# Moving four shared tiles behind the last expert, and the widening of expert weights from GpSimd to VectorE

### What does this kernel compute?

```python
_, idx = jax.lax.top_k(scores + bias[None, :], K)          # K = 4 of E = 32
...
h = jax.nn.silu(jnp.einsum('ecd,edi->eci', xe, W1)) * jnp.einsum('ecd,edi->eci', xe, W3)
ye = jnp.einsum('eci,eid->ecd', h, W2)
...
yrows = ye[eid, posc] * gflat[:, None]
out = yrows.reshape(-1, K, D).sum(axis=1)
out = out + jax.nn.silu(X @ sw1.T) * (X @ sw3.T) @ sw2.T
```

### What does the change do?

Only 1 + 11 shared tiles are left among the experts: one first, the others spread over the 16 pairs as the integer division gives (five pairs get none behind them). The last four stand behind the last expert. The widening of the gate and up weights, and that of the shared expert's, is taken from GpSimd and given to VectorE, which does an expert's in the step in which the tile two experts before it has just had its hidden rows formed. What is computed stays the same.

```diff
-    ORDER = [None] + [r for k in range(E1 // 2) for r in (2 * k, 2 * k + 1, None)][:-1]
+    FIRST, REST = 1, 4
+    EARNED = [(k + 1) * (B - FIRST - REST) // (E1 // 2) - k * (B - FIRST - REST) // (E1 // 2) for k in range(E1 // 2)]
+    ORDER = [None] * FIRST + [r for k in range(E1 // 2) for r in [2 * k, 2 * k + 1] + [None] * EARNED[k]] + [None] * REST
+    assert ORDER.count(None) == B
...
         @block.gpsimd
-            def widen(r):
-                if r == EARLY1:
-                    pool.wait_ge(w_loaded, 16 * 3)
-                if r >= U:
-                    pool.wait_ge(gu_ready, TILE_OF[r - U] + 1)
-                pool.tensor_copy(w13[:, r % U], expert(r)[:, 0:2 * D]).then_inc(w13_ready, 1)
...
-            pool.tensor_copy(w13s[:], st.w_early[:, EARLY1, 0:2 * D]).then_inc(w13s_ready, 1)
-            for r in range(U):
-                widen(r)
             for r in range(E1):
-                if r + U < E1:
-                    widen(r + U)
                 send(r)
...
         @block.vector
+            def widen(r):
+                if r == EARLY1:
+                    dve.wait_ge(w_loaded, 16 * 3)
+                if r >= U:
+                    dve.wait_ge(gu_ready, TILE_OF[r - U] + 1)
+                dve.tensor_copy(w13[:, r % U], expert(r)[:, 0:2 * D]).then_inc(w13_ready, 1)
...
+            dve.tensor_copy(w13s[:], st.w_early[:, EARLY1, 0:2 * D]).then_inc(w13s_ready, 1)
             for n in range(-2, TILES):
                 if n + 2 < TILES:
                     low(n + 2)
                 if 0 <= n + 1 < TILES:
                     hidden(n + 1)
+                if n == 0 - (FIRST == 1):
+                    for r in range(U):
+                        widen(r)
+                if n + 1 < TILES and ORDER[n + 1] is not None and ORDER[n + 1] + U < E1:
+                    widen(ORDER[n + 1] + U)
                 if n >= 0 and ORDER[n] is None:
                     add_shared(n)
```

### What does the profiler show before the change?

How to read it: one execution, slowest core, us unless ns; L and a number is a source line. 1 busy time by engine, 2 the same in 40 slices (tenths; PEclk the granted TensorE clock), 3 DMA queues, 4 the chain that set the end, 5 groups by cost and what they waited for, 6 DMA issues and landing times. The chain is left out here.

```text
span 2688.9 us, 52316 instructions
## 1 busy us (share of the span) xinstructions
PE 2433.6 (91%) x18343; PEld 2036.5 (76%) x18343; DVE 1884.3 (70%) x5093; ACT 1138.6 (42%) x2096; POOL 1019.7 (38%) x1426
## 2 busy tenths in 40 slices
PE   3999998899999699999999999997896899996797
PEld 2887787566666499999999999996774566664692
DVE  6999993567677566666766677666774588886464
ACT  2656654455555422222222222222482666653462
POOL 3555554111111165325744255211112145554672
PEclk7999999899999799999999999998998999997899
DMA  3334101323222020003212212104002345320428
GB/s 114 104 118 141 60 1 24 84 71 117 71 71 53 33 87 32 31 28 119 74 34 68 77 31 72 35 28 139 31 1 59 84 115 132 84 73 2 139 86 318
DMA packets 164252, 204.44 MB, mean 76 GB/s; under 512 B 21059, under 2 KB 138350, under 8 KB 164080
## 3 DMA queue, kind: packets, MB, share of 16 engines
q1 hardware_dynamic: 134576, 155.45, 19.6%
q0 software_dynamic: 15648, 23.70, 2.7%
q10 hardware_dynamic: 13856, 23.07, 2.3%
HBM read 95.76 MB, written 75.45 MB: 64 GB/s over the span
## 5 line engine op out<-in xcount | busy, mean ns | idle before, releaser
L2026 PE MATMUL m_gu<-m_x_hi,m_w_hi 128*128 128x256 f32 x1632 | 459.7, 282 | 2.0 <-DVE m_x_lo L2088 2.0
L2026 PE MATMUL m_gu<-m_x_hi,m_w_lo 128*128 128x256 f32 x1632 | 455.5, 279 | 0.0
L2026 PE MATMUL m_gu<-m_x_lo,m_w_hi 128*128 128x256 f32 x1632 | 455.4, 279 | 0.0
L2058 ACT ACTIVATE m_sg<-m_gu 128x256 f32<-128x256 f32 x408 | 156.9, 385 | 648.0 <-PE m_gu L2026 648.0
L2107 DVE TENSOR_TENSOR m_h<-m_sg,m_gu 128x256 f32<-128x256 f32 x408 | 171.2, 420 | 239.9 <-ACT m_sg L2058 237.6
L1406 ACT ACTIVATE x_pt<-x_ps 128x1024 f32<-128x1024 f32 x256 | 262.1, 1024 | 175.0 <-PE x_ps L1144 169.9
L2026 PEld LDWEIGHTS m_gu<-m_x_hi,m_w_hi 128*128 128x128 f32 x1632 | 309.1, 189 | 4.8 <-DVE m_x_lo L2088 2.4
L2026 PEld LDWEIGHTS m_gu<-m_x_lo,m_w_hi 128*128 128x128 f32 x1632 | 307.4, 188 | 0.0
L2026 PEld LDWEIGHTS m_gu<-m_x_hi,m_w_lo 128*128 128x128 f32 x1632 | 307.1, 188 | 0.0
L1542 DVE CUSTOM_DVE_ANT_0 x_ps<-x_ps,c_mb 128x256 f32<-128x256 f32 x512 | 201.4, 455 | 106.0 <-PE x_ps L1144 105.9
L2013 PE MATMUL m_yp<-m_w_hi,m_h_hi 128*128 128x256 f32 x816 | 238.9, 293 | 7.0 <-DVE m_h_lo L2109 5.8
(11 more groups left out here) (365 smaller groups left out, 5535.5 us busy)
## 6 DMA issues: line engine op xcount, KB each, us to landing
yt<-zero SPq DMA_DIRECT2D x8, 2048.0 KB, 10.6
m_yr<-yt SPq DMA_DIRECT2D x16, 1024.0 KB, 16.8
x_qpack<-x_qh SPq DMA_DIRECT2D x124, 128.0 KB
x_kpack<-x_kh SPq DMA_DIRECT2D x124, 128.0 KB
m_x<-xs SPq DMA_DIRECT2D x36, 258.0 KB, 2.7
xs<-zero SPq DMA_DIRECT2D x8, 1072.0 KB, 5.9
m_x<-xs SPq DMA_DIRECT2D x32, 268.0 KB, 3.1
c_cx<-in_ctx SPq DMA_DIRECT2D x32, 256.0 KB, 3.4
```

Of the source, the lines that this page charges most:

```text
L2026: ins = pe.matmul(gu[:, m % 4, n, :], wp[n][:, c, m * P:m * P + P], xp_[:, c, :], start=(c == 0 and k == 0), stop=(c == KC - 1 and k == 2))
L2058: act.activation(sg[:, m % 4, :], gu[:, m % 4, 0, :], ACT.Silu).then_inc(silu_ready, 1)
```

### How long did it take before?

| what | value |
|---|---|
| median of 3 runs | 2680.37 us (2672.46 to 2682.73) |
| profiled execution, its own time | 2690.56 us |
| its span | 2688.9 us |
| 2560 to 2580 us: PE busy | 19.74 of 20 us |
| 2560 to 2580 us: DVE, ACT, POOL busy | 13.17, 13.47, 15.02 us |
| 2620 to 2640 us: PE busy, DMA share | 14.12 us, 0.54 |
| 2640 to 2660 us: PE busy, DMA share | 19.57 us, 1.03 |

### Faster or slower?

The kernel needs nearly the same time, 0.36% less.

The median after is 2671.79 us (42 runs, 2658.22 to 2681.06), before 2681.97 us (42 runs). The ratio is 0.9964, 95% interval 0.9954 to 0.9975: about 9.7 us faster (0.0036 x 2682), between 6.7 and 12.3.

What follows compares the result with a forecast made beforehand. TensorE was taken to set the pace in the second mixture, and the 16 gathering loads behind the last expert. 9.1 - 2 - 3 gave about 4 us gained: 2676 us, 8 times in 10 between 2667 and 2685.

Steps and rivals of the forecast that it cites:

- the 0.5%: Whole kernel: the case that the time stays within 0.5% of before, given chance 0.85.
- mechanism: Behind the last expert: four shared tiles run during sends and first loads, so loads start up to 9.1 us earlier.
- charge for the widening: VectorE, steps with destination search and added shared tile: 32 new widenings make it later, net 3 us lost.
- late rows: Third pair of experts: comes one tile earlier while its rows land at the same time, about 2 us lost waiting.
- first widenings: Start of the second mixture: first two widenings stand behind the first tile's product, absorbed in the first wait, no charge.
- late start of the sums: Behind the last expert: sums start about 4 us later relative to the sends, absorbed because eight loads are allowed ahead.
- way to the other side: VectorE: every widening also waits for GpSimd's sends, about 0.4 us on most of 32, making VectorE the limit, about 2687 us.

### Why the forecast held, and why its sum was under half of what was measured

The forecast was 2676 us in a range of 2667 to 2685, within 0.5% of before, as a gain of about 4 us. Measured were 2671.8 us and a gain of 9.7 us (6.7 to 12.3). The range, the direction and the 0.5% held; the sum was too small, and the range was wide enough to hold any gain up to about 13 us.

**The main cause.** Five tiles of the shared expert no longer stand ahead of the last expert's sends. Each costs TensorE 0.94 + 0.86 + 0.47 = 2.27 us, five of them 11.35 us; they run while the sends and the first gathering loads are under way. The first gathering load was issued 126.09 us into the stage before and 116.31 us after, and the end followed it 59.13 us and 58.54 us later. With four of the five put at the front of the stage, and all else as in the changed kernel, that load came at 121.35 us and the stage took 180.51 us instead of 174.85.

**The mechanism was right, the count was not.** The forecast reckoned four tiles, 9.1 us, from the constant that puts four at the end. The integer division puts the eleventh of the spread tiles behind the last pair too, so five stand there. This is 2.27 us of the missing gain, and could have been read from the diff.

**The charge for the widening did not come.** The forecast charged a net 3 us for VectorE's new work, by a copy of 512 elements that had taken 601 ns: VectorE is late in each step in which it both adds a shared tile and finds destinations, and would be later with a widening there. Measured, such a step (from one low part to the next) took 2.53 to 2.71 us before and 2.59 to 2.66 us after, from the third pair to the last but one. The widening brings 0.42 us. The destinations, which before ended with a send of GpSimd's in 13 of 16 cases, fell in these steps from 0.45 to 0.61 us to 0.17 to 0.29 us. One such step of VectorE's, before and after:

```profile
2612.14 0.69 DVE L2744 TENSOR_TENSOR m_x_lo<-m_ps,m_x_hi 128x512 fp32r<-128x512 f32 x1 [1.66 <-ACT m_x_hi L2681]
...
2613.07 0.68 DVE L2753 TENSOR_TENSOR rows<-rows,m_ps 128x512 f32<-128x512 f32 x1
...
2614.32 0.47 DVE L2768 TENSOR_SCALAR m_dest<-m_spot 128x4 uint32<-128x4 f32 x1
2614.71 0.68 DVE L2744 TENSOR_TENSOR m_x_lo<-m_ps,m_x_hi 128x512 fp32r<-128x512 f32 x1
```

```profile
2586.65 0.69 DVE L2736 TENSOR_TENSOR m_x_lo<-m_ps,m_x_hi 128x512 fp32r<-128x512 f32 x1 [1.25 <-ACT m_x_hi L2673]
...
2587.58 0.42 DVE L2747 CAST m_w<-m_w_late 128x512 fp32r<-128x512 bf16 x1
2587.92 0.68 DVE L2752 TENSOR_TENSOR rows<-rows,m_ps 128x512 f32<-128x512 f32 x1
...
2589.20 0.28 DVE L2767 TENSOR_SCALAR m_dest<-m_spot 128x4 uint32<-128x4 f32 x1
2589.27 0.68 DVE L2736 TENSOR_TENSOR m_x_lo<-m_ps,m_x_hi 128x512 fp32r<-128x512 f32 x1
```

With the order of before and VectorE widening, the stretch from the second expert to the loads took 111.08 us against 111.37: alone, the move is worth 0.3 us.

**The thinner order also saved stalls, which the forecast left out.** From TensorE's start on the third pair to the last expert but one, the changed kernel passes four tiles fewer, 9.08 us, and is 10.43 us shorter. The other 1.35 us are VectorE's lateness, which comes once for each shared tile among the experts. From the fifth expert to the last but one, the kernel before took 92.75 us for 39 tiles, 4.2 us more than 39 x 2.27, with 13 shared tiles among them; the changed kernel took 82.28 us for 35 tiles, 2.8 us more, with 9. That is 0.32 and 0.31 us for each shared tile: the price stayed, four fewer pay it.

**But the order needs the widening off GpSimd.** With the new order and GpSimd still widening, the stage took 181.47 us: 3.75 us gained in place of 10.37. Where two pairs follow each other without a shared tile, GpSimd has four sends of 1.28 us and two widenings of 0.63 us for a pair, 6.4 us, while TensorE needs 4.54 us for its two tiles. TensorE then waited seven times, 6.8 us in all, and each time went on 0.1 us after a widening had ended on GpSimd. The forecast took the move off GpSimd as a cost on VectorE, and didn't price what GpSimd would have done in the thinner order.

**The late rows cost somewhat more than forecast.** About 2 us were charged for the third pair, which comes one tile earlier while its rows land no sooner; TensorE waited 2.39 us for them instead of 0.17, and they came 0.65 us later in the stage, so 2.27 + 0.65 = 2.9 us went here. With those rows asked for ahead of the late weights the wait was gone and the stage took 173.18 us.

**The first widenings were not absorbed where the forecast had it.** They were to vanish in the first wait. TensorE waited 0.71 us for them behind that wait, and the second expert was scaled 15.43 us into the stage instead of 14.72. In the changed kernel the wait for the third pair's rows, which follows, covers this.

**The late start of the sums was absorbed, as forecast.** They began 12.2 us after the first load was issued instead of 6.1, 6 us later where the forecast had about 4, and the rest was still 0.59 us shorter.

The sum as measured, in us: 11.35 for five tiles, less 2.92 for the third pair, plus 1.35 for the stalls is 9.78 up to the loads, and with 0.59 behind them 10.37. The 1.35 is what the loop leaves over; the stalls counted above account for it.

**The way to the other side** was that every widening also waits for GpSimd's sends, with 2687 us. It didn't come: one widening of the loop took 620 ns, the others about 420. The timeline of the changed kernel shows when VectorE is held and when it isn't:

```profile
2504.63 0.97 POOL L2562 DMA_INDIRECT yt<-m_y,m_dest  x1 [0.30 <-DVE m_dest L2767]
...
2505.24 0.62 DVE L2747 CAST m_w<-w_early 128x512 fp32r<-128x512 bf16 x1
...
2530.85 0.97 POOL L2562 DMA_INDIRECT yt<-m_y,m_dest  x1 [0.30 <-issue]
...
2531.19 0.42 DVE L2747 CAST m_w<-w_early 128x512 fp32r<-128x512 bf16 x1
...
2532.13 0.97 POOL L2562 DMA_INDIRECT yt<-m_y,m_dest  x1 [0.31 <-issue]
...
2532.81 0.28 DVE L2767 TENSOR_SCALAR m_dest<-m_spot 128x4 uint32<-128x4 f32 x1
```

The widening from 2531.19 to 2531.61 began 0.34 us into a send, lies inside it (it ends at 2531.82), and is no longer than elsewhere; the same holds for three more that began 0.32 to 0.35 us into one. The widening of 620 ns began 0.61 us into a send. The destinations that began 0.61 to 0.70 us into a send ended with it, as here at 2533.09 with the send that ends at 2533.10; they take 0.17 us where no send holds them. So it mattered when in a send an instruction began, and all but one widening of this kernel began early in a send, in its last 0.1 us, or outside. The page "SBUF — State Buffer" of the Trainium skill, section "SBUF: two separate sides", says that a VectorE instruction in a two-port performance mode and a GpSimd instruction share a pair of ports, that whichever starts first has it for the whole instruction, and that the other blocks. The trace agrees for the destinations, but not for the widening at 2531.19, which ran beside a send that had started first; in which mode either instruction runs the trace doesn't say. What of a send holds VectorE stays open.

### What carries over to other kernels?

Work that nothing waits for until a late sum is worth most behind the last work that something does wait for, as long as the transfers behind it leave TensorE idle: here 2.27 us a tile against a place among the experts, and 5.0 us for four against a place at the front, where they fill waits. Before thinning such filler (here the shared tiles) out of a loop, add up for each in-order engine what it does in the thinnest stretch, since an engine with slack on average can lead there: GpSimd had 6.4 us of work per 4.54 us of TensorE's. And list the order that a formula gives, rather than read it off its constants.

### What did the runs show of the hardware that was not expected?

TensorE's clock behind the last expert: before, TensorE idled 5.82 us until the first sum; after, the shared tiles and the seeding bridged that. The stretch of the first sums in the kernel before, and in the changed one (us; busy us and count of PE, PEld, DVE, ACT, POOL; PEclk, DMA share, GB/s):

```profile
2635.90:2640.00 4.10, 4.09 (x5) 1.85 (x6) 1.50 (x2) 0.00 (x0) 0.00 (x0) 0.50 1.02 415
```

```profile
2616.50:2620.30 3.80, 3.54 (x10) 1.27 (x8) 1.95 (x5) 0.00 (x0) 0.00 (x0) 1.00 1.03 411
```

At 0.50, the level of 1.2 GHz, the first group of four matmuls took 3.80 us; at 1.00, the level of 2.4 GHz, 1.73 us. It gained little here: the end followed the first gathering load by 58.54 us instead of 59.13, with the loads at 411 to 415 GB/s in both.
